# Attention that begins with one 512-token unit, and value products of two key tiles at a time

**Profile.** The page is one execution under the profiler, slowest core; times in us unless marked ns, Lnnn a source line. Parts: engine busy times, 40 slices in busy tenths (PEclk is TensorE's granted clock), DMA queues, the critical chain, the costliest instruction groups (busy, mean ns, idle before and its releaser), DMA issues.

```text
span 1027.4 us, 15907 instructions
## 1 busy us (share of the span) xinstructions
PE 864.0 (84%) x5884; PEld 335.3 (33%) x5884; DVE 816.2 (79%) x1590; ACT 609.7 (59%) x713; POOL 154.4 (15%) x198
## 2 busy tenths in 40 slices
PE   4878879999999999999999999999999948725671
PEld 3544431222222222222222222222222204624561
DVE  2355569899999999999999999999999968762252
ACT  0555530777777777777777777777777743221220
POOL 7800000000000000000000000000000073345163
PEclk9886785999999999999999999999999976755797
DMA  4149136111212111111101101110114674694681
GB/s 136 21 98 146 27 83 153 40 58 52 68 48 66 55 67 49 60 59 49 48 27 48 32 27 28 42 38 27 27 43 73 98 102 116 164 260 154 208 269 57
DMA packets 66047, 82.80 MB, mean 81 GB/s; under 512 B 17032, under 2 KB 45514, under 8 KB 65972
## 3 DMA queue, kind: packets, MB, share of 16 engines
q1 hardware_dynamic: 58548, 59.93, 24.8%
q0 software_dynamic: 7424, 21.89, 6.0%
HBM read 39.96 MB, written 41.75 MB: 80 GB/s over the span
## 4 chain that ended last, share of the span: by engine, by line
PE 48%; DVE 15%; SPq 14%; DMA 9%; issue 6%; ACT 4%; POOL 3%; POOLq 0%; DVEq 0%; ACTq 0%
PE ps L604 15%; PE ps L594 13%; PE ps L580 11%; SPq L265 10%; DVE mx L933 7%; DMA qst<-mrow 4%; PE ps L538 2%; SPq L246 2%; SPq L255 1%; PE ps L510 1%; PE ps L648 1%; DMA res_area<-in_L_ffn_b 1%; ACT probs_area L773 1%; PE ps L499 1%; POOL out_h L472 1%
## 5 line engine op out<-in xcount | busy, mean ns | idle before, releaser
L933 DVE TENSOR_REDUCE mx<-ps 128x1 f32<-128x512 f32 x1024 | 636.3, 683 | 32.5 <-PE ps L580 32.1
L802 ACT ACTIVATE probs_area<-ps 128x1024 f32<-128x1024 f32 x512 | 496.2, 1021 | 217.7 <-PE ps L594 215.8
L604 PE MATMUL ps<-probs_area,vaug 128*32 128x512 f32 x2048 | 274.5, 608 | 0.6 <-ACT probs_area L802 0.6
L594 PE MATMUL ps<-qst,kst 64*128 64x512 bf16 (+1 forms) x2048 | 269.1, 381 | 0.8 <-DMA qst<-mrow 0.6
L580 PE MATMUL ps<-kst,qst 64*128 64x512 bf16 x1024 | 238.9, 395 | 34.2 <-DMA qst<-mrow 28.3
L580 PEld LDWEIGHTS ps<-kst,qst 64*128 64x128 bf16 x1024 | 73.6, 93 | 343.5 <-DVE mx L933 230.4
L594 PEld LDWEIGHTS ps<-qst,kst 64*128 64x128 bf16 (+1 forms) x2048 | 100.0, 95 | 101.6 <-ACT probs_area L802 9.2
L435 POOL CAST mpc<-nmx 128x16 bf16<-128x16 f32 x32 | 6.2, 193 | 748.0 <-DVE nmx L940 748.0
L604 PEld LDWEIGHTS ps<-probs_area,vaug 128*32 128x32 f32 x2048 | 40.4, 108 | 62.9 <-issue 60.3
L901 DVE BATCH_NORM_STATS2 stats<-ps 128x6 f32<-128x256 f32 x32 | 11.0, 418 | 48.7 <-PE ps L538 48.7
L510 PE MATMUL ps<-probs_area,early 128*128 128x512 f32 x80 | 37.1, 618 | 5.4 <-ACT probs_area L722 5.4
(11 more groups left out here) (139 smaller groups left out, 527.2 us busy)
## 6 DMA issues: line engine op xcount, KB each, us to landing
qst<-q_dram SPq DMA_DIRECT2D x384, 32.0 KB, 1.8
xd_dram<-pay_area POOLq DMA_DIRECT2D x16, 514.0 KB, 3.5
a_dram<-acc SPq DMA_DIRECT2D x32, 256.0 KB, 2.1
pay_area<-xd_dram SPq DMA_DIRECT2D x4, 1028.0 KB, 5.7
probs_area<-xd_dram SPq DMA_DIRECT2D x4, 1028.0 KB, 7.7
qst<-mrow SPq DMA_DIRECT2D x256, 1.0 KB
early<-a_dram SPq DMA_DIRECT2D x32, 128.0 KB, 6.9
kst<-k_dram SPq DMA_DIRECT2D x12, 256.0 KB, 13.2
```

What stands on the lines that cost most here:

```text
L594: mm = pe.matmul(ps[:, EXP_BANK + 2 * j + a, :], kst[p0:p1, r, hj, t * P:(t + 1) * P], qst[p0:p1, i % 4, r, j, :], start=(r == 0), stop=(r ...
L604: mm = pe.matmul(ps[32 * j:32 * j + 32, PV_BANK, :], vaug[:, hg, (t * HG + j) * 32:(t * HG + j) * 32 + 32], probs[:, 2 * (t % RING) + j // ...
L802: act.activation(probs[:, 2 * (t % RING) + j, :], ps[:, EXP_BANK + 2 * j:EXP_BANK + 2 * j + 2, :].rearrange("p b n -> p (b n)"), ACT.Exp, ...
L933: dve.tensor_reduce(mx[:, m % 2, col, half:half + 1], ps[:, MAX_BANK + u % NMAX, :], AX.X, ALU.max).then_inc(sm["max_done"], 1)
```

**Timings so far.**

- median of 3 runs: 1030.59 us (1020.47 to 1031.9)
- the profiled execution, its own time: 1029.15 us
- its span: 1027.4 us
- PE busy: 864.0 us (84%)
- DVE busy: 816.2 us (79%)
- ACT busy: 609.7 us (59%)
- mean granted TensorE clock: 0.902 of full speed
- chain that ended last, by engine: PE 48%, DVE 15%, SP's queue 14%, DMA 9%

**Computes.**

```python
h = (U * s @ Vt)[x]                       # U: 25000 x 64, Vt: 64 x 256
y = layernorm(h)
q = relu(y @ Wq.T + bq); k = relu(keys @ Wk.T + bk); v = relu(values @ Wv.T + bv)
score = einsum('bhsd,bhtd->bhst', qh, kh) / 4           # 16 heads of 16
a = einsum('bhst,bhtd->bhsd', softmax(score), vh)
a = transpose(a, (0, 1, 3, 2)).reshape(q.shape)
h = h + a + y
h = h + ffn(layernorm(h))                 # 8 experts, top-1, capacity 512, by one-hot dispatch
```

**Patch.** The prelude is reordered and re-tiled. Tokens form eight units of 512. Keys and unit 0 come first; the values, key half 1 and unit 1 follow before the loop, units 2 and 3 are worked on beside the first maxima, and units 4 to 7 inside blocks 4 to 7 and 10 to 13 of the loop. The query projection uses a table folded from the centred `Vt` and `Wq`, applied to gathered rows scaled by the layernorm's factor. All this work shares the two double-bank PSUM slots of the scores, in the order of the list `SEQ`. Splits of later units, their scaling and the residual's scaling run on GpSimd. Weights and biases are loaded through ScalarE's queue.

In the loop, the heads' pieces are stacked interleaved, so that `load_q` has 6 transfers instead of 12 and `load_m` 4 instead of 8; the second score product uses 64 rows instead of 34. The block's maximum is negated one reduction earlier. The value products of two key tiles are issued together after every second turn, and the attention output is stored for two blocks at a time. The number of PSUM banks for maxima (3) and the distance of 11 turns stay.

```diff
-MAX_ROW = 32
+MAX_ROW = 2
 AHEAD = 11
+LATE = 4
+BATCHES = ((0,), (1,), (2, 3), (4, 5, 6, 7))
+SEQ = ["KT0", "KT1", "T0", "E0", "K0", "R0", "T1", "Q0", "E1", "K1", "VT0", "VT1", "VP0", "VP1",
+       "R1", "T2", "Q1", "T3", "E2", "E3", "R2", "R3", "Q2", "Q3"]
+for i in range(NBLK):
+    for t in range(TT):
+        SEQ += [("S", i, t, 0), ("S", i, t, 1)]
+        if LATE <= i < LATE + 4:
+            SEQ += {1: [f"T{i}"], 5: [f"E{i}"]}.get(t, [])
+        if LATE + 6 <= i < LATE + 10:
+            SEQ += {1: [f"R{i - 6}"], 5: [f"Q{i - 6}"]}.get(t, [])
...
 # SyncE
             def load_m(i):
 
                 sp.wait_ge(sm["mrow_ready"], i + 1)
-                for c in range(2):
-                    rows = qst[MAX_ROW + c:P:64, i % 4, 1].rearrange("a j (t q s) -> a (j t) q s", q=4, s=32)
-                    for q in range(4):
-                        sp.dma_start(rows[:, :, q, :], mrow[32 * q + 16 * c:32 * q + 16 * c + 16, :]
-                                     ).then_inc(sm["m_loaded"], 16)
+                rows = qst[MAX_ROW:P:32, i % 4, 1].rearrange("x j (t q s) -> x (j t) q s", q=4, s=32)
+                for q in range(4):
+                    sp.dma_start(rows[:, :, q, :], mrow[32 * q:32 * q + 32, :]).then_inc(sm["m_loaded"], 16)
...
 # GpSimd
-            for m in range(NBLK):
+            split_q(1)
+            split(k32[1], kp[1], "K1", "k_split1")
+            split_rest(k32[1], kp[1], "k_split1", 1)
+            split_max(0)
+            scale_tokens(2)
+            scale_tokens(3)
+            split_q(2)
+            split_max(1)
+            split_q(3)
+            pool.wait_ge(sm["zset"], 1)
+            for m in range(2, NBLK):
                 split_max(m)
...
+                if 6 <= m < 10:
+                    scale_residual(m - 6)
+                if m == LATE + 6:
+                    for u in range(4, 8):
+                        scale_tokens(u)
+                if 12 <= m < 16:
+                    split_q(m - 8)
...
 # TensorE
+            def open_slot(name):
+
+                n = SLOT[name]
+                if n >= 2:
+                    pe.wait_ge(sm["slot_done"], n - 1)
+                return 2 * (n % 2)
...
                     score(i, t, 1)
                     if n < 2 * STEPS:
                         maximum(n + 1)
-                    if i or t:
+                    if t % 2 == 0 and i + t:
+                        pv(*divmod(TT * i + t - 2, TT))
                         pv(*divmod(TT * i + t - 1, TT))
+                    if i == NBLK - 1 and t == TT - 1:
+                        pv(i, t - 1)
+                    if LATE <= i < LATE + 4:
+                        if t == 1:
+                            turn_tokens(i)
+                        if t == 5:
+                            embed(i)
+                    if LATE + 6 <= i < LATE + 10:
+                        if t == 1:
+                            turn_scaled(i - 6)
+                        if t == 5:
+                            project_q(i - 6)
 
             for n in range(2 * AHEAD):
                 maximum(n)
+                if n == 1:
+                    turn_scaled(1)
+                if n == 2:
+                    turn_tokens(2)
...
+                if n == 21:
+                    project_q(2)
+                    project_q(3)
...
 # VectorE
                 for v in range(32):
                     unit(32 * m + v)
-                    if m and v == 1:
+                    if m and v == 0:
                         negate(m - 1)
-                    if m and v == 3:
+                    if m and v == 2:
                         turn_max(m - 1)
```

More of the change, by code:

```diff
@@ new lines, in build @@
+        values_in = probs_area[:, 4096:6144].rearrange("p (n h) -> p n h", n=TT)
+        vT = probs_area[:, 6144:8192].rearrange("p (k t) -> p k t", k=KC)
+        k32 = [probs_area[:, 0:1024], res_area[:, 7168:8192]]
+        kp = [res_area[:, 4096 + 1536 * c:4096 + 1536 * (c + 1)].bitcast(BF16).rearrange("p (r t) -> p r t", r=3)
+              for c in range(KC)]
+        q32 = [early[:, 1024 * n:1024 * (n + 1)] for n in range(2)]
+        qp = [early[:, 2048 + 1536 * n:2048 + 1536 * (n + 1)].bitcast(BF16).rearrange("p (r s) -> p r s", r=3)
+              for n in range(2)]
@@ new lines, in build @@
+        uT = [early[:, 5120 + 256 * n:5120 + 256 * (n + 1)] for n in range(2)]
+        usT = [early[:, 5632 + 256 * n:5632 + 256 * (n + 1)] for n in range(2)]
+        us = [early[:, 6144 + 256 * n:6144 + 256 * (n + 1)].rearrange("p (j r) -> p j r", j=UB) for n in range(4)]
+        ZERO_PARTS = 16
+        zeros = pay_area[:, 0:E * CAP // ZERO_PARTS // P * PAY]
+        gemb = pay_area[:, 1028:3076].rearrange("p (g j r) -> p g j r", g=NTG, j=J)
+        wload = pay_area[:, 3076:4612].rearrange("p (w c h) -> p w c h", w=3, c=KC)
@@ L153, in build @@
         x_load = [p[:, 0:HG] for p in pays[0:4]]
[L155 to L173, removed]
+        RDEN_PAIRS = ((0, 12), (12, NPAIR))
         num = [early[:, 0:2048], early[:, 2048:4096]]
@@ L229, in _ @@
[L229 to L257, removed]
+            for a in range(2):
+                sp.dma_start(vt[64 * a:64 * a + R], Vt).then_inc(sm["vt_loaded"], 16)
@@ new lines, in _, with store_k @@
+            for a in range(2):
+                sp.dma_start(srank[64 * a:64 * a + R], s_rank.rearrange("(r o) -> r o", o=1), allow_slow_non_contiguous=True
+                             ).then_inc(sm["vt_loaded"], 16)
+            sp.dma_start(values_in, values.rearrange("o (n p) h -> p (o n) h", p=P)).then_inc(sm["values_loaded"], 16)
+            def store_k(c, r):
+                if r == 0:
+                    sp.wait_ge(sm["slot_done"], SLOT[f"K{c}"] + 1)
+                else:
+                    sp.wait_ge(sm[f"k_split{c}"], r)
+                sp.dma_start(k_dram[r, c * P:(c + 1) * P], kp[c][:, r]).then_inc(sm[f"k_stored{c}"], 16)
@@ new lines, in load_q @@
+            def load_q(i, n):
+                u, hg = unit_of(i), block_of(i)[1]
+                if i:
+                    sp.wait_ge(sm["q0_loaded"], 64 * (i + n))
+                    sp.wait_ge(sm["q1_loaded"], 32 * i)
+                for r, pc in enumerate(PIECES[n]):
+                    x0 = hg % 2 * 64
+                    sp.dma_start(qst[r:P:4, i % 4, n],
+                                 q_dram[pc, u, hg // 2, x0:x0 + 64].rearrange("(j x) s -> x j s", j=2)
+                                 ).then_inc(sm[f"q{n}_loaded"], 16)
@@ new lines, in load_m @@
+                for q in range(4):
+                    sp.dma_start(rows[:, :, q, :], mrow[32 * q:32 * q + 32, :]).then_inc(sm["m_loaded"], 16)
+            store_k(0, 0)
+            store_k(0, 1)
+            sp.wait_ge(sm["k_stored0"], 32)
+            for r in range(4):
+                load_k(0, 0, r)
+            sp.wait_ge(sm["q_stored0"], 32)
+            load_q(0, 0)
+            store_k(0, 2)
+            sp.wait_ge(sm["q_rest_stored0"], 16)
+            sp.wait_ge(sm["k_stored0"], 48)
@@ new lines, in _ @@
+            sp.wait_ge(sm["kones_set"], 1)
+            for r in range(2):
+                load_k(0, 1, r)
+            sp.wait_ge(sm["qzero_set"], 1)
+            load_q(0, 1)
+            for r in range(3):
+                store_q(1, r)
+            sp.wait_ge(sm["q_stored1"], 48)
+            load_q(1, 0)
+            load_q(1, 1)
+            load_m(0)
+            for r in range(3):
+                store_k(1, r)
+            for r in range(3):
+                store_q(2, r)
+            sp.wait_ge(sm["q_stored2"], 48)
@@ new lines, in _, with store_acc @@
+            load_q(2, 0)
+            load_q(2, 1)
+            sp.wait_ge(sm["k_stored1"], 48)
+            sp.wait_ge(sm["k0_loaded"], 64)
+            sp.wait_ge(sm["k1_loaded"], 32)
+            for n in range(2):
+                for r in range(len(KPIECES[n])):
+                    load_k(1, n, r)
+            for r in range(3):
+                store_q(3, r)
+            def store_acc(p):
+                sp.wait_ge(sm["acc_ready"], 2 * p + 2)
+                sp.dma_start(a_dram[p], acc[:, p % 2]).then_inc(sm["acc_stored"], 16)
@@ L298, in block_sp @@
                         mid()
+                if 12 <= i < 16:
+                    for r in range(3):
+                        store_q(i - 8, r)
                 if end:
@@ L509, in project, with project_k @@
+            def project_k(c):
+                b0 = open_slot(f"K{c}")
+                for half in range(2):
                     for k in range(KC):
-                        mm = pe.matmul(ps[:, 6 + n % 2, :], wT[:, w, k, c * P:(c + 1) * P],
-                                       yT_v[:, k, half * 512:(half + 1) * 512], start=(k == 0), stop=(k == 1))
-                    mm.then_inc(sm["chunk_ready"], 1)
+                        mm = pe.matmul(ps[:, b0 + half, :], wT[:, 1, k, c * P:(c + 1) * P],
+                                       kT[:, k, half * 512:(half + 1) * 512], start=(k == 0), stop=(k == 1))
```

(175 more changed lines are left out.)

544 lines of the change are left out of this document (280 added, 264 removed).

**Forecast.** VectorE's back-to-back row-maximum reductions were taken to bound the loop, after a prelude delaying first scores. Sum: 1030.6 - 98 - 30 + 87 + 5 = 994, say 990 us, range 900 to 1015.

**After the run.**

| | before | after |
|---|---|---|
| median | 1031.24 us (1020.47 to 1035.95, 4 runs) | 1071.4 us (1070.77 to 1076.07, 4 runs) |
| profiled execution, its own time | 1029.15 us | 1070.77 us |
| its span | 1027.4 us | 1069.0 us |

A forecast was written before the change was run, and what follows sets the result against it.

The forecast's parts named there:

- the pair of value products: Loop: pairing makes a gap of about 2.6 us, starving VectorE 0.7 us per pair; about 124 pairs cost 87 us.
- The term for the wait on the row of maxima: Loop, once a block: four issues and an earlier maximum remove TensorE's 0.95 us stall, 30 us over 32 blocks.
- The term for the prelude: Before the loop: first maxima near 50 us, first scores near 80 us, about 98 us less.
- the work for later units: Loop: work inserted for later units mostly fits in TensorE's slack in odd turns; given 5 us.
- The strongest way to slower: Starving by 1.1 us per pair while shared PSUM slots and GpSimd splits delay first scores to 125 us: about 1045 us.

**Why the prediction was wrong.**

**The main cause of the slowdown is the pair of value products, and the prediction had its mechanism.** VectorE reduces the maxima through three PSUM banks, one reduction each 0.60 to 0.62 us, and TensorE can't multiply a fourth until one is free. Two f32 value products in a row hold TensorE for 1.85 us; after that it still takes 0.43 us until the next reduction starts. VectorE runs out of maxima and idles 0.86 us per pair, and a block of the loop in which nothing else happens (a quiet block) takes 23.13 us. With the value products put back to one per turn the kernel took 984.31 us instead of 1071.4 us, 87.1 us less. The pair put alone into the kernel before made its blocks 23.3 us long, instead of 20.94 us. That the long gap does it was shown by value products in bf16: in the same order a pair took 0.57 us, VectorE had no idle time left, and a block took 19.34 us. The Trainium skill, page "Perfetto Trace Analysis", section "Optimization Strategy", says that the same gap repeating on an engine that should be saturated can mean that there isn't enough PSUM for the next tile. The trace agrees: 0.86 us per pair of turns, and three banks of maxima. Whether a fourth bank would close the gap was not tested.

**That its size came out too is partly luck.** The prediction had VectorE idle 0.7 us per pair, 87 us over 124 pairs. It gave VectorE 1.87 us of maxima in hand against a gap of 2.6 us; measured, VectorE had 1.42 us in hand when the pair began and the next reduction started 2.28 us after that. Its idle time of 0.86 us would be 107 us over 124 pairs. A quiet block got back 3.15 us when the pair was undone, which would be 98 us over 31 blocks, but the ten blocks with inserted work got back 22 us together and not 32 us.

**The term for the wait on the row of maxima was right, but it does not add to the pair's.** Four transfers and an earlier maximum were to remove 0.95 us per block, 30 us. With one value product per turn a quiet block takes 19.98 us, against 20.94 us before: 0.96 us each. With the pair in place the same step is worth little: blocks took 23.3 us with the pair alone in the kernel before, eight transfers and all, and 23.13 us in the changed kernel. In the first of these TensorE still waited 1.0 us per block for the row, but VectorE idled only after the pairs, four times 0.86 us.

**The term for the prelude was 27 us too large.** The prediction put the first maxima at 50 us and the first scores at 80 us, a gain of 98 us. They came at 68.71 us and, for the first exponential, at 107.07 us (178.09 us before): a gain of 71.0 us. What it had not counted is the projection of the values, which stands in TensorE's order ahead of the first maxima and runs from 43.7 to 68.7 us, from 50 us on at a granted clock of 0.51 of full speed. With that projection left out but for its bias, the first maxima came at 49.75 us and the kernel took 1053.14 us, 18.3 us less. From the first maxima to the first exponential it took 38.4 us, and 38.6 us in that run, not 30 us. These 8 us were not taken apart; ScalarE keeps the last inserted queries there (102.49 to 107.07 us) before it turns to the exponentials, but TensorE's first score waited for it only 1.44 us.

**The step that turned the sign is the work for later units, "5 us" in the prediction.** It argued that this work fits into TensorE's slack in odd turns. It looked at TensorE's time alone. The work also goes through the two PSUM slots of the scores, through ScalarE in its order, through buffers that must have been stored before they are overwritten, and through SyncE's queue. Block 1 waited 10.79 us because the row of its maxima stood in SyncE's queue behind the stores and loads of unit 3, and it is the largest part of the 12.6 us that the first block's stretch grew by. Blocks 4 to 13 together take 35 us more than as many quiet blocks. Together that is some 48 us. With the row sent ahead and the later queries split and stored one block earlier, the kernel took 1043.43 us, 28 us less: this part was the order in queues and the late release of buffers. The rest, about 1.9 us in each of blocks 4 to 7, 1 us in blocks 8 and 9 and 2.7 us in blocks 10 to 13, was not taken apart.

**The sum.** The predicted sum of 994 us lacks 27 us of the prelude and 43 us of inserted work; with these it is 1064 us, against 1071.4 us measured; the last 7 us are not assigned. The 43 us alone are more than the 37 us of gain that were forecast, the 27 us alone are not. Neither of the two figures that failed most, first maxima at 50 us and 5 us for inserted work, was taken from a row, and both were too low. So a forecast gain of 4% became a loss of 4.4%.

The strongest way to slower that the prediction named, 1.1 us of starving per pair with first scores at 125 us, is not what happened: these were 0.86 us and 107.07 us, and the inserted work does not stand in it. Its figure of 1045 us was also added up wrongly: with its own terms, 1030.6 - 53 - 30 + 136 + 5, it would be 1089 us. It gave slower a chance of 4%.

**What to carry to other kernels.**

Where one engine feeds another through a few buffers, look at the longest stretch in which the feeder does something else, not at its total: three buffers of 0.62 us covered 1.00 us of other work here and not 1.52 us, and bundling like work is bought with exactly this stretch. A wait of the feeder costs only what the fed engine idles for it: TensorE's wait of 1 us for a row cost a block 0.96 us without the pairs and some 0.2 us with them. Work moved into a loop should be priced on every in-order queue and buffer that it passes, above all where a short transfer that the loop waits for stands behind a store that waits for something else. And a prelude that is said to need "only the first unit" has to be read in the order of each engine's program: what stands in front of the first needed instruction is on the path, whether it is needed or not.

**What the runs showed of the hardware that was not expected.**

ScalarE's copy of 128x512 f32 from PSUM took 0.60 us with contiguous output (before) and 1.10 us (1096 ns in the page of after) when it permutes the queries on the way, so that neighbouring written elements lie 32 bytes apart. It is outside the path here: with one value product per turn it takes the same 1.10 us in blocks of 19.98 us. The Trainium skill, page "SBUF — State Buffer", section "Door 1: The DMA port swizzle", says that consecutive accesses to one 16-byte line go at full bandwidth and a new line for each access costs; the trace agrees, 1.10 us against 0.60 us, for one pattern; no run here isolates the cause.

The same f32 query products of a unit (64x256, eight records in the trace) took TensorE 2.02 us at 72.85 us, in a stretch with a granted clock of 0.51 (the 1.2 GHz level), and 1.13 us in block 12, where the granted clock was 1.00 from 427 to 429 us (the 2.4 GHz level):

```profile
72.85 2.02 PE L687 MATMUL ps<-early,pay_area 64*128 64x256 f32 x8
...
427.45 1.13 PE L687 MATMUL ps<-early,pay_area 64*128 64x256 f32 x8 [0.47 <-ACT probs_area L1043]
```

From 50 to 75 us the clock was at 0.51 although TensorE was busy 24.64 of these 25 us; in the 25 us before it had been busy 17.66 us, at 0.74. Such work, moved into the loop, thus cost TensorE less there than its rows in the prelude say; what the move cost here came from elsewhere.
